# Wider spacing of POOL's fills between indirect DMAs, and one routing product moved by a visit, in a fused block of two routed FFNs and a linear attention

## The chip, the cores and the metric

One core of one Trainium2 chip. The metric is the device time of one execution in microseconds (us). The kernel is written out by hand for the five engines: TensorE (PE), VectorE (DVE), ScalarE (ACT), GpSimd (POOL) and SyncE (SP); each runs its own list of instructions in order and waits for the others through semaphores.

## The reference, cut to what matters

```python
x = x + 0.5 * ffn(layernorm(x), W1, b1, W2, b2, Wg, bg)      # x: 2 x 2048 x 128
x = x + attn(layernorm(x), Wq, Wk, Wv, proj)
x = x + 0.5 * ffn(layernorm(x), W1, b1, W2, b2, Wg, bg)

def ffn(x, ...):                  # 4 experts, 128 -> 512 -> 128
    idx = argmax(softmax(x @ Wg + bg))
    h = gelu(x @ W1[e] + b1[e]);  y = h @ W2[e] + b2[e]      # for every expert e
    return y of the expert idx, token by token
def attn(x, ...):                 # linear attention, 32 features
    q', k' = elu(x Wq' proj) + 1, elu(x Wk' proj) + 1
    return (q' @ (k'^T v)) / (sum(q') + 1e-8)
```

All data is float32. Only the expert that a token chose counts, so the kernel sorts the tokens by expert and sends each token through one expert.

## The kernel before, in words

The work has four phases: phase 0 and 1 are the first FFN of batch row 0 and row 1, phase 2 and 3 the second FFN of row 0 and row 1. The linear attention of a row lies beside the phases in between. A row has 2048 tokens, T = 16 tiles of 128 sorted tokens. As an expert's tokens end inside a tile, a phase takes V = 19 visits (16 tiles + 3 borders); a visit is one tile through one expert. The program counts visits s = 0 to 75 through all four phases; v is the visit within its phase.

One visit runs like this. PE computes `up(s)` (four float32 products into PSUM tile U, L959), ACT the gelu (L1144), PE `down(s)` (four products into DN, L970), and DVE's `finish(s)` (L721) adds the masked result into the tile of tokens. `up` runs three visits ahead of `down` (`UP_LEAD`). Beside that DVE normalises the tiles to come (`norm`, L697), PE turns them (`turn_in`, L950), ACT copies them (`copy_in`, L1138), and DVE adds the bias of the second layer (`residual`, L709). For each visit SP copies the expert's weights and bias, a slab of 322 KB, within the on-chip memory (L342), into one of seven buffers; the copy waits for the `residual` of the visit that last used the buffer.

POOL does the indirect DMAs. `gather(f, b, t)` (L433) fetches the 128 rows of tile t of batch row b, from the table of token numbers `src` that the routing computed; `scatter(b, t)` (L445) writes a finished tile to the output. Ahead of each of these that is not `second`, `rested` (L419) waits until the issue before is through and then fills a scratch tile `rest` with zeros: 512 columns by default, 256 (`columns=2 * P`) at the end. A call with `second=True` leaves out that wait and the fill. The order on POOL is written out by hand, visit by visit; `begun(s)` holds POOL back until the visit before has finished. In phase 2 POOL is held by `begun` up to visit 9 only (`FIRST1` = 10). From there on its list is: the 16 gathers of row 1, two in a visit's turn, then the scatters of row 0's tiles 6 to 15 (`DONE0` = 6), then those of row 1's tiles 0 to 15. A scatter waits for its tile's last `finish`; nothing else holds POOL in that list. Before the change each of the 16 gathers has a fill of 256 columns, and of the scatters every second one, up to tile 10 of row 1.

The routing of row 1's first FFN lies in phase 0 (`HOT0` = 5): DVE computes `route_hot` in visit 5, `route_slots` in visit 6, and in visit 7 `route_hots` (L645), three of the four groups of one-hot tiles `SL`; ACT makes the fourth group (L1166, L1169). `inverse` (L933) is 16 small bf16 products of PE, four a group, each group behind a wait for its `SL`; DVE's `route_src` makes `src` from it in visit 9. For this row alone `inverse` is cut in two: groups 0 and 1 at the end of PE's visit 8, groups 2 and 3 in visit 9 between `down(9)` and `up(12)`. For the later two routings it is one piece in that second place.

Of the kernel before, what the change touches and what calls it, by code (L numbers as in the profile page):

```python
# [16 lines left out]
def need(eng, stage, j):  # L17
    if j >= 0:
        eng.wait_ge(stage.sem, j + 1)
# [15 lines left out]
def build(nc, x, wq, wk, wv, proj, w1, b1, w2, b2, wg, bg, out):  # L35
# [3 lines left out]
    P = 128  # L39
    B, L, D = x.shape  # L40
# [26 lines left out]
    with ExitStack() as ctx:  # L67
# [127 lines left out]
        def ph_of(f, b):  # L195
            return 2 * f + b
# [4 lines left out]
        def row(f, b, t, lo=0, n=D):  # L201
            return g_rows(f, b)[:, t * RW + lo:t * RW + lo + n]
# [51 lines left out]
        def need_hots(eng, r, g):  # L254
            if g < hots_of(r):
                need(eng, rt["sl"], sum(hots_of(i) for i in range(r)) + g)
            else:
                need(eng, rt["sla"], far_hots(r, g))
# [17 lines left out]
        FIRST0, FIRST1 = HOT0 + 4, HOT1 + 4  # L276
# [87 lines left out]
        def _(eng):  # L364
# [49 lines left out]
            def rested(columns):  # L414

                k = next(count)
                need(eng, issued, k - 1)
                if k:
                    eng.memset(rest[:, 0:columns], 0.0)  # L419

            def gather(f, b, t, second=False, columns=4 * P):

                if second:
                    next(count)
                else:
                    rested(columns)
                if t == 0:
                    need(eng, rt["src"], ph_of(f, b))
                    if f == 0:
                        eng.wait_ge(s_rows0[b], 32)  # L430
                    else:
                        eng.wait_ge(s_rows1[b], 16 * NG)
                eng.indirect_dma_start(out=row(f, b, t, 0, RW), out_offset=None, in_=(rows0, rows1)[f][b],  # L433
                                       in_offset=bass.IndirectOffsetOnAxis(ap=src[f][b][:, t:t + 1], axis=0),
                                       engine_sem=issued.sem)\
                   .then_inc(s_gather[b][t], 16)

            def scatter(b, t, second=False, columns=4 * P):
                if second:
                    next(count)  # L440
                else:
                    rested(columns)
                need(eng, ffn["out"], ph_of(1, b) * V + t + NE - 1)
                index = G1[b][:, t * RW + D + 2:t * RW + D + 3].bitcast(i32)
                eng.indirect_dma_start(out=out_rows, out_offset=bass.IndirectOffsetOnAxis(ap=index, axis=0),  # L445
                                       in_=row(1, b, t), in_offset=None, engine_sem=issued.sem).then_inc(s_scatter, 16)

            def begun(s):
                need(eng, ffn["out"], s - 1)

            def attention_pow(ph, v):
                o = ph - 1
                if ph < B and v == V - 1:
                    pow_la(ph, NG - 1)
                if ph > 0 and v in (4, 5, 6):
                    pow_lb(o, v - 4)
                if ph > 0 and v == 6:
                    pow_lb(o, 3)
                if ph < B and v in VAR_AT[ph]:
                    pow_la(ph, VAR_AT[ph].index(v))  # L460

            def place_tiles(r):
                need(eng, rt["a1"], r)
                need(eng, rt["inv"], r - 1)
                eng.tensor_tensor(AV[:, :, 1, :], A1[:, :, :], lane_f[:, 0:T].unsqueeze(2).to_broadcast([P, T, T]), ALU.mult)\  # L465
                   .then_inc(s_av, 1)
# [1 line left out]
            EARLY0, NEXT0, NEXT1 = 8, V - FIRST0, V - FIRST1  # L468

            SCATTERS = {v: (v - 4,) for v in range(4, FIRST1)}  # L470
            DONE0, PAIRS1 = FIRST1 - 4, 10

            pow_front(0, 0)
            pow_front(0, 1)
# [28 lines left out]
            for v in range(V):  # L503
                s = 2 * V + v
                if v < FIRST1:
                    begun(s)
                for t in range(NEXT1 + 2 * v, min(NEXT1 + 2 * v + 2, T)):
                    gather(1, 0, t)
                attention_pow(2, v)
                for t in SCATTERS.get(v, ()):  # L510
                    scatter(0, t)
                if v == HOT1 + 1:
                    place_tiles(3)
                if FIRST1 <= v < FIRST1 + T // 2:
                    gather(1, 1, 2 * (v - FIRST1), columns=2 * P)
                    gather(1, 1, 2 * (v - FIRST1) + 1, columns=2 * P)
            for k, (b, t) in enumerate([(0, t) for t in range(DONE0, T)] + [(1, t) for t in range(T)]):
                scatter(b, t, second=(k % 2 == 1 or (b, t) > (1, PAIRS1)), columns=2 * P)
            eng.wait_ge(s_scatter, 16 * B * T)


# [366 lines left out]
        def _(eng):  # L888
# [37 lines left out]
            def inverse(ph, c_lo, c_hi):  # L926
                if c_lo == 0:
                    need(eng, rt["cb"], ph)
                    eng.wait_ge(s_av, 2 * ph + 2)
                for t in range(c_lo * GS, c_hi * GS):  # L930
                    if t % GS == 0:
                        need_hots(eng, ph, t // GS)
                    i = eng.matmul(S2[:, 0:2 * T], SL[:, t, :], AV[:, t, :, :].rearrange("p c t -> p (c t)"),  # L933
                                   start=(t == 0), stop=(t == T - 1))
                if c_hi == NG:
                    rt["inv"].done(i)
# [37 lines left out]
            def side_turn(b, g):  # L974
                k = b * NG + g
                need(eng, ffn["out"], b * V + g * GS + GS - 1 + NE - 1)
                if k == 0:
                    need(eng, rt["lgm"], 1)
                elif g == 0:
                    need(eng, lb["x2"], (b - 1) * NG + NG - 1)  # L980
                else:
                    need(eng, la["kq"], k - 1)
                for i in range(GS):
                    n = eng.transpose(S1[:, i * P:(i + 1) * P], row(0, b, g * GS + i), ident[:, :])  # L984
                sd["xT"].done(n)
# [25 lines left out]
            def la_q(b):  # L1011
                need(eng, la["z"], b)
                for g in range(NG):
                    i = eng.transpose(S1[:, g * P:(g + 1) * P], KQ[b][:, 1, g * P:(g + 1) * P], ident[:, :])
                la["qT"].done(i)

            def la_kv(b):
                need(eng, la["gts"], b)
                la["kv"].done(eng.matmul(S2[:, P:P + D + NE], GT[:, :], WvT[:, :], start=True, stop=True))
# [46 lines left out]
            for s in range(2 * B * V):  # L1066
                ph, v = divmod(s, V)
                hot_at = HOT0 if ph == 0 else HOT1
                o = ph - 1
                if ph in (1, 2) and v == 0:  # L1070
                    side_turn(o, NG - 1)
                down(s)
                if ph in (1, 2):
                    if v == 3:
                        la_kv(o)
                        la_q(o)
                    if v == 4:
                        lb_num(o, 1)
                    if v == 5:
                        lb_num(o, 3)  # L1080
                for ahead in groups_of(ph, v):
                    turn_in(*ahead)
                if ph in (1, 2):
                    if v == 0:
                        side_kq(o, NG - 1)
                    if v == 2:
                        la_sum(o, 2, 4)
                if ph < B + 1 and v == hot_at + 2:
                    counts(ph + 1)
                if ph in (1, 2) and v == hot_at + 4:  # L1090
                    inverse(ph + 1, 0, NG)
                if ph == 0 and v == hot_at + 4:
                    inverse(ph + 1, 2, 4)
                if s + UP_LEAD < 2 * B * V:
                    up(s + UP_LEAD)
                if (ahead := chunk_ahead(s, UP_LEAD + 1)):
                    load_visits(*ahead)
                if ph < B and v in TURNS:
                    side_turn(ph, TURNS.index(v))
                if ph < B and v - 1 in TURNS:  # L1100
                    side_kq(ph, TURNS.index(v - 1))
                if ph in (1, 2):
                    if v == 1:
                        la_sum(o, 0, 2)
                    if v == 2:
                        la_fold(o)
                    if v in (3, 4):
                        lb_num(o, 2 * (v - 3))
                if ph == 0 and v == hot_at + 3:
                    inverse(ph + 1, 0, 2)  # L1110


        @block.scalar
# [145 lines left out]
```

## Time and profile before

| | us |
|---|---|
| three timed runs | 247.31, 249.6, 250.7 (median 249.6) |
| the profiled execution | 246.61 |
| its span, first to last instruction | 244.9 |
| around the span | 1.7 |
| PE busy | 215.1 (88%) |
| POOL busy | 160.0 (65%) |
| DVE busy | 158.5 (65%) |
| ACT busy | 129.4 (53%) |

The table's engine rows are an account of busy time over the whole span, an average over stages. The views by stretch, and the idle time ahead of single instructions, tell where the time is set. PE's clock is granted by the chip in two levels (full, 2.4 GHz, shown as 1.00, and half, 1.2 GHz, shown as 0.50).

### The profile page before, as it was taken

To read this page: it belongs to the slowest core of one execution; us is meant where nothing else is said; L and a number is where in the kernel's file an instruction comes from. 1 tells how busy PE (TensorE), PEld (TensorE's weight loads), DVE (VectorE), ACT (ScalarE), POOL (GpSimd) and SP (SyncE) were. 2 spreads that over 40 slices of the span, in tenths; PEclk is the share of its full clock that TensorE was granted. 3 is DMA by queue.
4 is the path that set the end of the run, shared out by engine and by line. 5 is a ranking of instruction groups with operands and counts; after the bars stand their busy time and mean duration, and the time that the engine had idled before them with its cause. 6 is when DMAs were issued, how large, how long until landed. Compare 5 with 4: busy or idle time off the path is not lost. (4 is left out here: it accounts for less than half of the span.)

```text
span 244.9 us, 6365 instructions
## 1 busy us (share of the span) xinstructions
PE 215.1 (88%) x1786; PEld 201.7 (82%) x1786; DVE 158.5 (65%) x633; ACT 129.4 (53%) x410; POOL 160.0 (65%) x225
## 2 busy tenths in 40 slices
PE   8889999967999899998998999999949580999993
PEld 7879998957999888797997988789939470999993
DVE  3799635569489978999788898988721211344432
ACT  0645075726566597256756686267513322477660
POOL 7224889844538784551648788887888888255564
PEclk9999999995899999999999999999985978599999
DMA  4997378762335544275046534358274332355401
GB/s 98 338 372 248 111 262 301 269 221 78 122 126 185 181 152 145 90 285 221 16 158 230 188 90 149 138 212 302 84 231 154 104 122 86 128 185 199 153 32 43
DMA packets 22502, 41.69 MB, mean 170 GB/s; under 512 B 3635, under 2 KB 8643, under 8 KB 22470
## 3 DMA queue, kind: packets, MB, share of 16 engines
q1 hardware_dynamic: 18496, 34.24, 38.0%
q0 software_dynamic: 3072, 6.82, 10.8%
q8 instruction: 16, 0.26, 0.4%
q10 hardware_dynamic: 902, 0.23, 0.4%
q14 instruction: 16, 0.13, 0.2%
HBM read 9.41 MB, written 6.82 MB: 66 GB/s over the span
## 5 line engine op out<-in xcount | busy, mean ns | idle before, releaser
L1144 ACT ACTIVATE hT<-U,slab 128x128 f32<-128x128 f32 x304 | 86.4, 370 | 67.5 <-PE U L959 38.3
L959 PE MATMUL U<-hT_in,slab 128*128 (+1 forms) x608 | 86.5, 288 | 0.3
L970 PE MATMUL DN<-W,hT 128*128 (+1 forms) x608 | 85.5, 286 | 0.0
L959 PEld LDWEIGHTS U<-hT_in,slab 128*128 128x128 f32 x608 | 77.9, 201 | 2.3 <-issue 1.8
L970 PEld LDWEIGHTS DN<-W,hT 128*128 128x128 f32 x608 | 77.8, 201 | 0.6 <-issue 0.4
L433 POOL DMA_INDIRECT G<-rows,src x64 | 62.7, 980 | 14.5 <-issue 9.9
L721 DVE SCALAR_TENSOR_TENSOR G<-DN,mask,G 128x128 f32 (+1 forms) x76 | 26.5, 348 | 51.5 <-PE DN L970 27.6
L445 POOL DMA_INDIRECT out_dram<-G x32 | 31.6, 988 | 20.1 <-DVE G L721 15.5
L419 POOL MEMSET rest<- 128x512 f32 (+1 forms) x78 | 35.1, 450 | 8.9 <-DVE G L721 3.8
L950 PE MATMUL TR<-ident,xn 128*128 128x128 f32 x64 | 15.3, 291 | 14.3 <-issue 11.0
L1138 ACT ACTIVATE hT_in<-TR 128x128 f32<-128x128 f32 (+1 forms) x44 | 14.5, 330 | 25.1 <-PE TR L950 17.5
L697 DVE TENSOR_SCALAR xn<-G 128x128 f32<-128x128 f32 x64 | 22.5, 372 | 6.6 <-DMA G<-rows,src 5.5
L709 DVE SCALAR_TENSOR_TENSOR G<-slab,mask,G 128x128 f32 (+1 forms) x60 | 21.1, 351 | 6.2 <-DVE G L721 4.5
L950 PEld LDWEIGHTS TR<-ident,xn 128*128 128x128 f32 x64 | 8.6, 149 | 16.0 <-issue 16.0
L404 POOL TENSOR_TENSOR RS<-VE,neghalf 128x4 f32<-128x4 f32 x8 | 8.3, 1039 | 14.3 <-DVE VE L733 14.3
L891 PE MATMUL DN<-mean_w 128*128 128x128 f32 x104 | 14.4, 296 | 1.1 <-POOL mean_w L365 1.1
L891 PEld LDWEIGHTS DN<-mean_w 128*128 128x128 f32 x104 | 13.6, 210 | 1.1 <-POOL mean_w L365 1.1
L465 POOL TENSOR_TENSOR AV<-A,lane_f 128x256 bf16<-128x256 bf16 x4 | 3.3, 834 | 14.4 <-DVE A L640 14.4
L409 POOL TENSOR_TENSOR G<-VE,neghalf 128x4 f32<-128x4 f32 x8 | 8.3, 1065 | 4.7 <-DVE VE L791 4.6
L399 POOL TENSOR_TENSOR XR<-VE,neghalf 128x8 f32<-128x8 f32 x4 | 6.8, 1696 | 5.1 <-DVE VE L555 5.0
L726 DVE BATCH_NORM_STATS2 ST<-G 128x6 f32<-128x128 f32 x32 | 8.8, 287 | 1.8 <-issue 1.5
L645 DVE TENSOR_TENSOR SL<-slot_i,lane_b 128x512 bf16<-128x512 int32 x12 | 9.2, 818 | 0.0
(163 smaller groups left out, 220.3 us busy)
## 6 DMA issues: line engine op xcount, KB each, us to landing
slab<-W SPq DMA_DIRECT2D x76, 322.0 KB
rows<-XR SPq DMA_DIRECT2D x4, 576.0 KB, 5.8
rows<-G SPq DMA_DIRECT2D x8, 288.0 KB
X<-in_L_attn_x_dram SPq DMA_DIRECT2D x4, 256.0 KB, 6.5
XR<-in_L_attn_x_dram SPq DMA_DIRECT2D x2, 512.0 KB, 9.3
W<-in_L_ffn_W_dram SPq DMA_DIRECT2D x1, 1024.0 KB, 11.9
W<-in_L_ffn_W_dram SPq DMA_DIRECT2D x4, 256.0 KB, 5.9
G<-rows,src POOLq DMA_INDIRECT x64, 2.8
```

The lines of the kernel that those rows point to most:

```text
L419: eng.memset(rest[:, 0:columns], 0.0)
L433: eng.indirect_dma_start(out=row(f, b, t, 0, RW), out_offset=None, in_=(rows0, rows1)[f][b], in_offset=bass.IndirectOffsetOnAxis(ap=src[f] ...
L445: eng.indirect_dma_start(out=out_rows, out_offset=bass.IndirectOffsetOnAxis(ap=index, axis=0), in_=row(1, b, t), in_offset=None, engine_se ...
L697: ffn["norm"].done(eng.tensor_scalar(xn[k % NXN][:, :], row(f, b, t), row(f, b, t, D, 1), row(f, b, t, D + 1, 1), ALU.subtract, ALU.mult))
L709: ffn["res"].done(eng.scalar_tensor_tensor(out=r, in0=slab[s % NSLAB][:, F + NC:SW], scalar=mask[f][b][:, v:v + 1], in1=r, op0=ALU.mult, o ...
L721: ffn["out"].done(eng.scalar_tensor_tensor(out=r, in0=DN[s % 2][:, 0:D], scalar=mask[f][b][:, v:v + 1], in1=r, op0=ALU.mult, op1=ALU.add))
L891: eng.matmul(DN[0][:, 0:P], mean_w[:, :], mean_w[:, :], start=True, stop=True)
L950: last = eng.transpose(TR[:, i * P:(i + 1) * P], xn[k % NXN][:, :], ident[:, :])
L959: i = eng.matmul(U[s % 3][:, c * P:(c + 1) * P], slab[s % NSLAB][:, c * P:(c + 1) * P], hT_in[ph % 2][:, bass.ds(v * P - expert_at[s], P)] ...
L970: i = eng.matmul(DN[s % 2][:, 0:D], hT[s % NHT][:, c * P:(c + 1) * P], W2[:, bass.ds(expert_at[s] + c * NE * D, D)], start=(c == 0 and not ...
L1138: ffn["xTs"].done(eng.activation(hT_in[ph % 2][:, first * P:(first + n) * P], TR[:, 0:n * P], ACT.Copy))
L1144: i = eng.activation(hT[s % NHT][:, c * P:(c + 1) * P], U[s % 3][:, c * P:(c + 1) * P], ACT.Gelu, bias=slab[s % NSLAB][:, F + c:F + c + 1])
```

## The change

Three edits. The second gather of each pair in row 1's last 16 gathers is `second`, so there is one fill of 256 columns for two gathers. Of the scatters after them every third has a fill, and none from tile 4 of row 1 on (the list k runs through row 0's tiles 6 to 15 and then row 1's tiles; fills stand at k = 0, 3, 6, 9 and 12). And row 1's first `inverse` runs as one piece in visit 9.

```diff
@@ -468,7 +468,7 @@
-            DONE0, PAIRS1 = FIRST1 - 4, 10
+            DONE0, TRIPLES1 = FIRST1 - 4, 3
@@ -513,9 +513,9 @@
                 if FIRST1 <= v < FIRST1 + T // 2:
                     gather(1, 1, 2 * (v - FIRST1), columns=2 * P)
-                    gather(1, 1, 2 * (v - FIRST1) + 1, columns=2 * P)
+                    gather(1, 1, 2 * (v - FIRST1) + 1, second=True)
             for k, (b, t) in enumerate([(0, t) for t in range(DONE0, T)] + [(1, t) for t in range(T)]):
-                scatter(b, t, second=(k % 2 == 1 or (b, t) > (1, PAIRS1)), columns=2 * P)
+                scatter(b, t, second=(k % 3 > 0 or (b, t) > (1, TRIPLES1)), columns=2 * P)
@@ -1087,10 +1087,8 @@
-                if ph in (1, 2) and v == hot_at + 4:
+                if ph < B + 1 and v == hot_at + 4:
                     inverse(ph + 1, 0, NG)
-                if ph == 0 and v == hot_at + 4:
-                    inverse(ph + 1, 2, 4)
@@ -1106,8 +1104,6 @@
-                if ph == 0 and v == hot_at + 3:
-                    inverse(ph + 1, 0, 2)
```

## Rows read from the trace of the kernel before

**Rows 1.** The profile page, granted TensorE clock in 40 equal slices, tenths.

```profile
PEclk9999999995899999999999999999985978599999
```

**Rows 2.** Windows: start:end, length, each engine's busy us (instructions), clock, DMA share, GB/s.

```profile
141.00:155.00 14.00, 13.81 (x128) 11.82 (x128) 12.39 (x41) 9.65 (x29) 12.19 (x16) 1.00 0.36 110
...
146.00:176.00 30.00, 29.25 (x253) 26.05 (x242) 25.64 (x103) 18.04 (x61) 24.76 (x33) 1.00 0.50 174
...
177.00:199.40 22.40, 15.77 (x91) 14.30 (x89) 4.48 (x16) 6.53 (x23) 19.04 (x30) 0.77 0.52 166
199.40:211.00 11.60, 4.95 (x28) 4.38 (x29) 1.94 (x7) 1.79 (x7) 8.69 (x12) 0.79 0.29 104
```

**Rows 3.** Waits: engine, line, releaser, total us, times, longest ("remote": no known releaser).

```profile
ACT hT L1144 <- remote: 17.9, 6, 4.1
```

**Rows 4.** Timeline 166 to 192: start, us, engine, line, [idle before <-releaser].

```profile
175.75 1.06 PE L959 MATMUL U<-hT_in,slab 128*128 x8
...
180.27 1.14 ACT L1144 ACTIVATE hT<-U,slab 128x128 f32<-128x128 f32 x4 [4.07 <-remote]
...
182.44 0.35 DVE L721 SCALAR_TENSOR_TENSOR G<-DN,mask,G 128x128 f32 x1 [4.27 <-remote]
```

**Rows 5.** Timeline of DVE: `finish` of visits 51, 56, 58 and 75.

```profile
177.20 0.35 DVE L721 SCALAR_TENSOR_TENSOR G<-DN,mask,G 128x128 f32 x1
...
199.38 0.35 DVE L721 SCALAR_TENSOR_TENSOR G<-DN,mask,G 128x128 f32<-128x128 f32 x1 [4.24 <-PE DN L970]
...
211.00 0.35 DVE L721 SCALAR_TENSOR_TENSOR G<-DN,mask,G 128x128 f32 x1 [3.45 <-remote]
...
240.85 0.35 DVE L721 SCALAR_TENSOR_TENSOR G<-DN,mask,G 128x128 f32<-128x128 f32 x1 [0.54 <-PE DN L970]
```

**Rows 6.** Timeline of POOL, 160 to 245: gathers and scatters of the last list.

```profile
172.59 0.98 POOL L433 DMA_INDIRECT G<-rows,src  x1 [0.43 <-issue]
...
194.76 0.95 POOL L433 DMA_INDIRECT G<-rows,src  x1 [0.15 <-issue]
...
199.05 0.97 POOL L445 DMA_INDIRECT out_dram<-G  x1 [0.16 <-issue]
200.33 0.95 POOL L445 DMA_INDIRECT out_dram<-G  x1 [0.30 <-issue]
...
201.81 0.96 POOL L445 DMA_INDIRECT out_dram<-G  x1 [0.16 <-issue]
...
208.69 0.96 POOL L445 DMA_INDIRECT out_dram<-G  x1 [0.30 <-issue]
...
219.39 0.96 POOL L445 DMA_INDIRECT out_dram<-G  x1 [0.68 <-DVE G L721]
```

**Rows 7.** All fills of the kernel by their line: durations ns min/median/max.

```profile
L419 POOL MEMSET rest<- x78: 311/519/578, 24.1 to 233.6; 128x512 f32 x51, 128x256 f32 x27
```

**Rows 8.** Timeline of PE, 52 to 66: around visits 8 and 9 of phase 0.

```profile
52.95 1.15 PE L959 MATMUL U<-hT_in,slab 128*128 x8
56.51 0.27 PE L933 MATMUL S<-AV,SL 128*128 128x32 bf16 x4 [2.41 <-DVE SL L645]
...
57.23 2.07 PE L970 MATMUL DN<-W,hT 128*128 x8
...
59.35 2.05 PE L959 MATMUL U<-hT_in,slab 128*128 x8
...
62.05 1.47 PE L970 MATMUL DN<-W,hT 128*128 x8
```

**Rows 9.** Timeline 50 to 66, DVE and ACT around the same place.

```profile
55.03 0.35 DVE L721 SCALAR_TENSOR_TENSOR G<-DN,mask,G 128x128 f32 x1
...
55.29 2.28 DVE L645 TENSOR_TENSOR SL<-slot_i,lane_b 128x512 bf16<-128x512 int32 x3
...
57.49 0.36 ACT L1138 ACTIVATE hT_in<-TR 128x256 f32<-128x256 f32 x1
...
58.56 0.35 DVE L721 SCALAR_TENSOR_TENSOR G<-DN,mask,G 128x128 f32 x1
```

## The prediction

> **What bounds the kernel now.** I read the granted clock on the page first. It falls twice in the span [rows 1]: briefly in slices 10 and 11, and in most of 30 to 35. PE's clock falls after PE has stood idle, so these are the two places where something other than PE sets the pace. The windows say the same: from 146 to 176 PE is busy for 29.25 of 30 us, but for 15.77 of 22.4 from 177 to 199.4, at a mean clock of 0.77, and 4.95 of 11.6 after that [rows 2]. The chain of waits runs through PE almost alone before and after. So a microsecond saved on PE before 176 arrives at the end, and the slow stretch has its own rule.
>
> What the slow stretch waits for is in the timeline. PE runs `up(54)` at 175.75 for 1.06 us, so it is through at 176.8; ACT's gelu of it starts at 180.27, released by nothing that the profile can name [rows 4]. DVE's `finish(52)` starts at 182.44 after 4.27 us of such idleness. ACT alone loses 17.9 us in six such waits [rows 3]. PE has done the work; its signals arrive late, here by 3.5 us. Meanwhile POOL issues its last list without a pause: 16 gathers from 172.59 to 195.71, ten scatters to 209.65 [rows 6]. When POOL falls silent the lateness ends: at 211.00 `finish(58)` runs, and from there visits take (240.85 - 211.00) / 17 = 1.76 us [rows 5]. Within the stretch `finish` runs at 177.20 (visit 51), 199.38 (56) and 211.00 (58) [rows 5]: five visits of 4.4 us beside gathers with a fill each, then two of 5.8 us beside scatters with a fill for two. So the rarer the fills, the slower the visits, by two points only. Where fills are 512 wide, as from 141 to 155, POOL is busy for 12.19 of 14 us with gathers, and PE for 13.81 [rows 2]: no lateness there.
>
> **The fills.** A fill of 256 columns takes 0.311 us [rows 7], but removing one saves less: scatter to scatter takes 200.33 - 199.05 = 1.28 us without a fill and 201.81 - 200.33 = 1.48 with one [rows 6], so 0.20 us. Gathers with one are 22.17 / 15 = 1.48 apart, the same. Eight fills go from the gathers and one of five from row 0's scatters (k = 0, 3, 6, 9 remain). The busy list ends 9 x 0.20 = 1.8 us earlier, at 207.85; the gathers end at 194.1 in place of 195.71. Five more fills go from row 1's scatters, but there each scatter waits 0.68 us for `finish` after the fill [rows 6], so they cover nothing: 0; without that cover they would give 5 x 0.20 = 1.0.
>
> What PE does in the shortened list is the unknown. The last late signals come 211.00 - 209.65 = 1.35 us behind the list's end; the same lag gives 209.2. How fast visits go beside gathers in pairs no row shows; the bounds are 4.4 us (gathers with single fills) and 5.8 us (scatters in pairs). I take the middle, 5.1, since the issue is a gather, as in the one, and the fills are spaced as in the other. From 177.20: (194.1 - 177.2) / 5.1 = 3.3 visits. For scatters in threes the nearest row is scatters in pairs: (209.2 - 194.1) / 5.8 = 2.6. Together 5.9 visits where 7 were done by 211.00. The missing 1.1 are made up afterwards at 1.76: +1.9. The fills in all: -1.8 + 1.9 = +0.1.
>
> Nothing is late next on POOL: a gather without a fill issues 0.20 us earlier than it would, and no `norm` of this stretch waits for a gather. `second` only takes a wait away.
>
> **The inverse in one piece.** In visit 8 of phase 0 PE ends `up(11)` at 54.1 (52.95 + 1.15) and stands for 2.41 us until DVE's first `SL` group [rows 8]. `down(9)` is queued behind that; it starts at 57.23 and takes 2.07 us, where `up(11)` took 1.15, because the clock has gone to half. `up(12)` starts at 59.35 and also takes 2.05. With the change `down(9)` goes first. It needs `finish(7)`, which ends at 55.03 + 0.35 = 55.4 [rows 9], so PE waits 1.3 us in place of 2.41 and runs `down(9)` from 55.4 to about 56.4. Then the inverse follows DVE's groups as they come, the third at 55.29 + 2.28 = 57.57 [rows 9], and ends near 57.85, 1.5 us earlier than now. `up(12)` needs ACT's copy, which ends at 57.85 too [rows 9]. So `up(12)` starts at 57.9 in place of 59.35: 1.45 us won, with the clock as before. If the clock stays full, `up(12)` and the four turns behind it end near 59.3, and `down(10)`, whose `finish(8)` is done at 58.9 [rows 9], starts there in place of 62.05: 2.75 won. Less idle time ahead speaks for full, the pause left for half; I take the middle, 2.1. Eight products are moved past `down(9)` and none past a DMA; DVE makes `src` after `finish(9)` from an unbroken run of work, so the gathers that follow don't move. If DVE or gathers hold the next visits, the gain can be 0; a loss would need the inverse to be later, which the sum excludes. From 62 to 176 PE is nearly always busy (29.25 of the last 30 us [rows 2]), so the gain stays.
>
> **The sum.** On the profiled execution: 246.61 (span 244.9, and 1.7 around it) - 2.1 + 0.1 = 244.6. That execution is the fastest of the four known: the runs have a median of 249.6 and the mean of all four is 248.6. The slow stretch is where such a spread can come from. So I take the change, -2.0, from 248.6: 246.6. A measurement tells about 2% from no change, here 5 us.
>
> **Rivals.** *Signals pass with the fills.* Between 177.2 and 209.8 there are 18 fills for the 7 visits, 2.6 a visit, beside gathers and scatters alike in kind. With the change 10 are left: 10 / 2.6 = 3.9 visits, 3.1 short, +5.5. With -1.8 and -2.1 that is +1.6: 250.2, slower than before. It decides from fewer than 7 - 3.9 / 1.76 = 4.8 visits in the list on. For it: the step from 4.4 to 5.8 us, and no lateness where fills are 512 wide. Against it: the 5.8 rests on two visits. At its worst two visits pass: 5 x 1.76 - 3.9 = +4.9, 253.5.
>
> *The spacing doesn't matter*, only the traffic: 4.4 us a visit throughout. By 209.2 that makes 7.2 visits, so -0.4 - 1.8 - 2.1 = -4.3: 244.3. For it: beside the first four gathers with 256-wide fills PE was not late; lateness begins at 176.8, not with the fills. Against it: the 5.8. The Trainium skill would have it so ("SBUF — State Buffer", section "SBUF: two separate sides"): the engines' side of the memory and the DMA side don't contend, and only GpSimd and VectorE share a port, so closer DMAs would cost TensorE nothing. The rows disagree with it as far as PE's signals go [rows 3, 4], though they concern signals and not memory ports. Its far end, lateness gone, leaves POOL as the bound: 16 scatters of row 1 at 1.28 behind 207.85, some 15 us less; I give that 1 in 20.
>
> *The inverse gives nothing*, because the visits behind it wait for DVE or for gathers: 248.6 + 0.1 = 248.7. For it: DVE has no pause there. Against it: PE's busy share afterwards.
>
> **Chances.** Forecast 0.40 (its own range 244.5 to 249), signals with the fills 0.20, spacing without effect 0.30, inverse without gain 0.10. The range is 241 to 251.5: it leaves out the far end of the second rival and its better half's tail (together 0.1) and the worse part of the first (0.1). Faster than 244.6 (2% under the median): two thirds of the 0.30 and 0.1 of the forecast, so 0.30. Slower than 254.6: the worst of the first rival, 0.08. Within: 0.62.
>
> **What would show it.** Right: gathers in pairs 2.76 us apart; the list's end 35.3 us after its first gather; 5.5 to 6.5 visits finished in it; the gap of 2.41 us ahead of the inverse gone, `down(9)` ahead of it, `down(10)` 1.5 to 2.7 us earlier against `finish(7)`. Wrong: visits in the list at 1.8 us (lateness gone) or fewer than 4.8 of them, a list that grows longer because something else holds POOL, or an inverse gain that is gone by phase 1.

## The result and the profile after

| | before | after |
|---|---|---|
| timed runs, ten each | median 248.1 us (243.98 to 250.7) | median 249.59 us (248.39 to 251.36) |
| profiled execution | 246.61 us | 248.78 us |
| its span | 244.9 us | 247.0 us |

The comparison gives a ratio of 1.016 with a 95% interval of 1.0095 to 1.0224. It leaves out, as disturbed, runs more than 1.5% above the fastest of their kernel, which takes away six of the ten runs of before; the two medians alone stand at 249.59 / 248.1 = 1.006. Either way the change gained nothing; whether it lost more than 2% stays open. Forecast were 246.6 us, with 241 to 251.5 as the range.

The page's row of the granted clock, and below it the waits (engine, line, releaser, total us, times, longest). Lines have moved by four: gelu is L1140 now.

```profile
PEclk9999999997999999999999999999977575999999
```

```profile
DVE G L721 <- remote: 25.3, 4, 9.0
...
ACT hT L1140 <- remote: 21.7, 3, 8.2
```

Beside [rows 1] the dip at slices 10 and 11 is all but gone; the late one is shorter and deeper. The waits without a known releaser are fewer and longer: ACT had six of at most 4.1 us [rows 3], now three of up to 8.2.

The windows of the slow stretch (columns as in [rows 2]):

```profile
175.00:192.20 17.20, 6.75 (x42) 6.16 (x41) 2.01 (x6) 3.43 (x12) 14.06 (x19) 0.80 0.49 152
192.20:203.70 11.50, 3.65 (x17) 3.46 (x17) 0.96 (x3) 0.28 (x2) 7.74 (x10) 0.65 0.22 75
203.70:215.00 11.30, 9.85 (x69) 9.71 (x70) 4.77 (x16) 7.35 (x29) 3.31 (x4) 0.75 0.36 136
215.00:243.00 28.00, 27.96 (x251) 27.77 (x249) 12.85 (x40) 18.14 (x63) 13.79 (x15) 1.00 0.37 138
```

PE works for 10.4 of the 28.7 us up to 203.7, where it worked for 15.77 of 22.4 before [rows 2]. From 215 on it is the bound again. Why it stands is in the timeline of 174 to 196:

```profile
175.07 1.15 PE L970 MATMUL DN<-W,hT 128*128 x8
...
176.06 1.06 PE L959 MATMUL U<-hT_in,slab 128*128 x8
...
178.04 0.35 DVE L721 SCALAR_TENSOR_TENSOR G<-DN,mask,G 128x128 f32 x1 [2.47 <-remote]
178.53 1.15 PE L970 MATMUL DN<-W,hT 128*128 x8 [1.41 <-issue]
...
185.24 0.35 DVE L721 SCALAR_TENSOR_TENSOR G<-DN,mask,G 128x128 f32 x1 [6.23 <-remote]
...
185.51 0.34 DVE L697 TENSOR_SCALAR xn<-G 128x128 f32<-128x128 f32 x1
...
185.90 0.47 PE L950 MATMUL TR<-ident,xn 128*128 128x128 f32 x1 [6.22 <-issue]
...
187.88 1.55 PE L970 MATMUL DN<-W,hT 128*128 x8
...
190.94 1.14 ACT L1140 ACTIVATE hT<-U,slab 128x128 f32<-128x128 f32 x4 [7.43 <-remote]
...
195.22 0.35 DVE L721 SCALAR_TENSOR_TENSOR G<-DN,mask,G 128x128 f32 x1 [9.00 <-remote]
```

Each `down(s)` waits for `finish(s - 2)`, so the one at 178.53, behind `finish(51)`, is `down(53)`, and the one at 175.07 is `down(52)`. `down(52)` ends at 175.07 + 1.15 = 176.22, and DVE takes it up at 185.24, 9.0 us later. `down(53)` ends at 179.68, its `finish` starts at 195.22, 15.5 us later. `up(55)` ends at 177.12, ACT's gelu of it starts at 190.94, 13.8 us later. (From 210 on, where nothing is late, 0.03 to 0.04 us lie between.) In between PE stands, since its next turn needs a `norm` that DVE runs after that `finish`. DVE's own signal is quick: the `norm` ends at 185.85, and PE's turn starts at 185.90. The next two `finish` start at 203.79 and 204.76, so three visits take (203.79 - 178.04) / 3 = 8.6 us each.

POOL in the same stretch, 160 to 245:

```profile
170.81 0.99 POOL L433 DMA_INDIRECT G<-rows,src  x1 [0.43 <-issue]
...
173.59 0.96 POOL L433 DMA_INDIRECT G<-rows,src  x1 [0.15 <-issue]
...
191.22 0.95 POOL L433 DMA_INDIRECT G<-rows,src  x1 [0.30 <-issue]
192.70 1.01 POOL L445 DMA_INDIRECT out_dram<-G  x1 [0.16 <-issue]
...
200.81 0.97 POOL L445 DMA_INDIRECT out_dram<-G  x1 [0.16 <-issue]
204.42 1.07 POOL L445 DMA_INDIRECT out_dram<-G  x1 [2.64 <-DVE G L721]
...
209.93 0.97 POOL L445 DMA_INDIRECT out_dram<-G  x1 [2.80 <-DVE G L721]
```

The first gather comes 1.8 us earlier than before [rows 6], and the 16 gathers are (191.22 - 170.81) / 15 = 1.36 us apart. Then something new: the scatter of row 0's tile 13 stands 2.64 us at 204.42, and that of tile 15 stands 2.80 us. They wait for their tiles' last `finish`, which PE's late visits have not reached. So POOL falls silent at 200.81 + 0.97 = 201.8, and about 2 us later the held signals are through.

Visits 8 and 9 of phase 0, where the other part of the change is (`finish(7)`, then PE):

```profile
55.42 0.35 DVE L721 SCALAR_TENSOR_TENSOR G<-DN,mask,G 128x128 f32 x1
...
55.91 2.07 PE L970 MATMUL DN<-W,hT 128*128 x8 [1.41 <-DVE G L721]
...
57.77 0.64 PE L933 MATMUL S<-AV,SL 128*128 128x32 bf16 x16
...
58.49 1.48 PE L959 MATMUL U<-hT_in,slab 128*128 x8
...
60.24 1.06 PE L970 MATMUL DN<-W,hT 128*128 x8
```

`down(9)` goes first, the idle 2.41 us [rows 8] are 1.41, and `down(10)` starts at 60.24 in place of 62.05.

### The profile page after: what moved, and what is told of

It is laid out like the page before. It is cut to its first block, busy times and chain, and to the rows that moved or that the text cites. A ratio compares the mean times of both kernels' runs of the same rounds, so it can differ in the third digit from the quotient of the medians.

```text
span 247.0 us, 6351 instructions
## 1 busy us (share of the span) xinstructions
PE 211.5 (86%) x1786; PEld 198.7 (80%) x1786; DVE 158.3 (64%) x633; ACT 129.7 (53%) x410; POOL 155.6 (63%) x211
## 4 chain that ended last, share of the span: by engine, by line
PE 23%; POOL 19%; another core or an unknown queue 10%; issue 10%; DVE 9%; DMA 2%; ACT 2%; DVEq 1%; POOLq 0%
PE U L959 11%; PE DN L970 10%; POOL G L433 8%; POOL rest L419 5%; POOL RS L404 3%; DMA G<-rows,src 2%; POOL out_dram L445 2%; ACT hT L1140 2%; POOL G L409 2%; DVE ST L788 1%; DVE SL L645 1%; DVE G L721 1%; PE TR L950 1%; DVE G L785 1%
## 5 line engine op out<-in xcount | busy, mean ns | idle before, releaser
L1140 ACT ACTIVATE hT<-U,slab 128x128 f32<-128x128 f32 x304 | 86.8, 371 | 71.5 <-PE U L959 40.6
L970 PE MATMUL DN<-W,hT 128*128 (+1 forms) x608 | 84.4, 284 | 3.0 <-DVE G L721 1.4
L959 PE MATMUL U<-hT_in,slab 128*128 (+1 forms) x608 | 85.0, 284 | 0.4
L970 PEld LDWEIGHTS DN<-W,hT 128*128 128x128 f32 x608 | 76.7, 198 | 4.3 <-issue 4.2
L959 PEld LDWEIGHTS U<-hT_in,slab 128*128 128x128 f32 x608 | 76.8, 198 | 2.3 <-issue 1.7
L419 POOL MEMSET rest<- 128x512 f32 (+1 forms) x64 | 30.9, 484 | 7.8 <-DVE G L721 3.4
L950 PEld LDWEIGHTS TR<-ident,xn 128*128 128x128 f32 x64 | 8.6, 148 | 21.2 <-issue 13.8
L891 PEld LDWEIGHTS DN<-mean_w 128*128 128x128 f32 x104 | 13.6, 210 | 1.1 <-POOL mean_w L365 1.1
```

Source lines behind the costliest of these rows:

```text
L891: eng.matmul(DN[0][:, 0:P], mean_w[:, :], mean_w[:, :], start=True, stop=True)
L950: last = eng.transpose(TR[:, i * P:(i + 1) * P], xn[k % NXN][:, :], ident[:, :])
L959: i = eng.matmul(U[s % 3][:, c * P:(c + 1) * P], slab[s % NSLAB][:, c * P:(c + 1) * P], hT_in[ph % 2][:, bass.ds(v * P - expert_at[s], P)] ...
L970: i = eng.matmul(DN[s % 2][:, 0:D], hT[s % NHT][:, c * P:(c + 1) * P], W2[:, bass.ds(expert_at[s] + c * NE * D, D)], start=(c == 0 and not ...
L1140: i = eng.activation(hT[s % NHT][:, c * P:(c + 1) * P], U[s % 3][:, c * P:(c + 1) * P], ACT.Gelu, bias=slab[s % NSLAB][:, F + c:F + c + 1])
```

## The experiments

The theory after these views: PE has done its work, but what it signals arrives late while POOL issues indirect DMAs closely, and the closer they stand the later. The rivals: fills themselves let signals through; the slab copies' traffic, which resumes at about 176, holds them back; each issue needs a gap of its own, whatever the mean.

**One part of the change alone.** First the inverse in one piece, with POOL's list of before; then POOL's list of the change, with the inverse of before.

```diff
-                if ph in (1, 2) and v == hot_at + 4:
+                if ph < B + 1 and v == hot_at + 4:
                     inverse(ph + 1, 0, NG)
...
```

> The kernel before with only the inverse in one piece. If the gain of 2.2 us seen at down(10) reaches the end: about 2 us under before, 246. If the dense POOL list gives it back, because the list only starts earlier and the lateness is the same: no change, 248.

249.08 us against 249.66, ratio 1.0016 (0.9962 to 1.007). A gain of 2 us, 0.992, lies outside the interval. DVE's timeline of this kernel:

```profile
178.15 0.35 DVE L721 SCALAR_TENSOR_TENSOR G<-DN,mask,G 128x128 f32 x1 [2.50 <-remote]
...
208.22 0.35 DVE L721 SCALAR_TENSOR_TENSOR G<-DN,mask,G 128x128 f32<-128x128 f32 x1 [5.72 <-PE DN L970]
```

Five visits in 30.07 us, 6.0 each, where the profiled execution of before took (211.00 - 177.20) / 7 = 4.8 [rows 5] beside the same list on POOL. The gain was there at 174 and was lost in the list. Whether the inverse has a hand in the slower pace, or two executions differ so much by themselves, one profile each cannot tell.

```diff
-                    gather(1, 1, 2 * (v - FIRST1) + 1, columns=2 * P)
+                    gather(1, 1, 2 * (v - FIRST1) + 1, second=True)
...
-                scatter(b, t, second=(k % 2 == 1 or (b, t) > (1, PAIRS1)), columns=2 * P)
+                scatter(b, t, second=(k % 3 > 0 or (b, t) > (1, TRIPLES1)), columns=2 * P)
```

> The kernel before with only the rarer fills. Signals pass with the fills (2.6 fills a visit in both traces): about 3.5 to 4 us over before, 252, with visits of 7 to 10 us beside the list. If the fills are harmless and the moved inverse made the change slow: 248, no change.

251.09 us, ratio 1.0105 (1.0043 to 1.0168): the fewer fills alone lose. Its `finish` of visits 50 to 53 start at 178.23, 184.91, 194.19 and 206.34, 9.4 us a visit.

**The list with wide fills.** The changed kernel with a fill of 512 columns ahead of every gather of the list and every scatter up to tile 3 of row 1, none behind that.

```diff
-                    gather(1, 1, 2 * (v - FIRST1), columns=2 * P)
-                    gather(1, 1, 2 * (v - FIRST1) + 1, second=True)
+                    gather(1, 1, 2 * (v - FIRST1))
+                    gather(1, 1, 2 * (v - FIRST1) + 1)
...
-                scatter(b, t, second=(k % 3 > 0 or (b, t) > (1, TRIPLES1)), columns=2 * P)
+                scatter(b, t, second=(b, t) > (1, TRIPLES1))
```

> The changed kernel with a fill of 512 columns ahead of every gather of row 1 and every scatter up to row 1's tile 3, none after. Signals pass with the fills, and a wide one lets all through: visits of about 1.8 us beside the list, no wait released by an unknown; the end is then POOL's own: 16 gathers at 1.7, 14 scatters at 1.7, 12 at 1.28 from 170.8 on, about 237 us, near 240 in all. If the lateness comes from the traffic beside the list and not from its fills: visits stay at 4 us or more and the longer list costs 5 us, 254.

240.42 us (240.1 to 241.36), ratio 0.9701 (0.9648 to 0.9753): 3% faster than before, with more fills. The clock on its page, its waits without a releaser, a piece of POOL's list and its end, and DVE's last `finish`:

```profile
PEclk9999999999999999999999999999999999999755
```

```profile
DVE G L721 <- remote: 1.4, 1, 1.4
```

```profile
173.86 0.53 POOL L419 MEMSET rest<- 128x512 f32 x1
174.53 0.95 POOL L433 DMA_INDIRECT G<-rows,src  x1 [0.15 <-issue]
...
176.22 0.95 POOL L433 DMA_INDIRECT G<-rows,src  x1 [0.15 <-issue]
...
221.81 0.96 POOL L445 DMA_INDIRECT out_dram<-G  x1 [0.30 <-issue]
...
235.73 0.96 POOL L445 DMA_INDIRECT out_dram<-G  x1 [0.30 <-issue]
```

```profile
220.41 0.35 DVE L721 SCALAR_TENSOR_TENSOR G<-DN,mask,G 128x128 f32<-128x128 f32 x1 [0.54 <-PE DN L970]
```

At 1.70 us from issue to issue one unnamed wait is left in the whole span, PE runs at full clock, and the last visit is done at 220.41 where before it was 240.85 [rows 5]. The end belongs to POOL now: scatters 1.27 apart without a pause until 235.73. The four runs lie within 1.3 us; the thirteen of before beside them spread over 4.9.

**No fills at all** in the list of the changed kernel.

```diff
-                    gather(1, 1, 2 * (v - FIRST1), columns=2 * P)
+                    gather(1, 1, 2 * (v - FIRST1), second=True)
...
-                scatter(b, t, second=(k % 3 > 0 or (b, t) > (1, TRIPLES1)), columns=2 * P)
+                scatter(b, t, second=True)
```

> The changed kernel without any fill in the last list. Signals pass with the fills: hardly any visit finishes until a scatter of row 0 has to wait for one, so waits of 10 us and more released by an unknown, and some 252 to 258. If only the spacing in time counts: issues 1.27 apart in place of 1.36, visits slightly slower than in the changed kernel, 250 to 251.

248.96 us in one execution. Its longest wait, DVE's timeline, and POOL's where it stops:

```profile
ACT hT L1140 <- remote: 27.3, 2, 21.5
```

```profile
172.96 0.35 DVE L721 SCALAR_TENSOR_TENSOR G<-DN,mask,G 128x128 f32 x1 [1.49 <-PE DN L970]
...
190.30 0.35 DVE L721 SCALAR_TENSOR_TENSOR G<-DN,mask,G 128x128 f32 x1 [13.93 <-remote]
...
200.18 0.35 DVE L721 SCALAR_TENSOR_TENSOR G<-DN,mask,G 128x128 f32 x1 [8.89 <-remote]
```

```profile
195.23 0.96 POOL L445 DMA_INDIRECT out_dram<-G  x1 [0.30 <-issue]
200.81 0.96 POOL L445 DMA_INDIRECT out_dram<-G  x1 [4.62 <-DVE G L721]
```

The signals stuck as foretold, two visits in 27.2 us, but the time did not rise to 252 or more. POOL's list meets a tile that isn't finished at 196.2 and stops for 4.62 us, and the signals come. That bounds the loss here: a denser list runs into its own brake sooner. It also says that a visit can pass without any fill, so fills are not what carries signals.

**The inverse again, with wide fills**: the kernel with wide fills, its inverse cut in two as before.

> The kernel with 512-wide fills (240.4) with the inverse cut in two again, as in the kernel before. If the inverse's 2 us were won and only given back to the dense list: the list, which sets the end here, starts about 1.8 us later, 242.2. If the moved inverse gains nothing that lasts: 240.4.

243.24 us (242.77 to 243.65), ratio to before 0.98 (0.9747 to 0.9852), against 240.42 with the inverse in one piece: 2.8 us, or 2.5 by the two ratios, whose intervals just touch. The first gather of the list starts at 174.63 instead of 171.10, the last scatter at 239.28 instead of 235.73. That the inverse made this is not shown: `up(11)`, which runs ahead of it, is 2.8 us later already (first this kernel, then the one with the inverse in one piece):

```profile
55.62 1.15 PE L959 MATMUL U<-hT_in,slab 128*128 x8
```

```profile
52.82 1.15 PE L959 MATMUL U<-hT_in,slab 128*128 x8
```

From `up(11)` to the first gather of the list, the three profiles with the inverse in two take 118.5 to 119.6 us, the nine with it in one piece 116.1 to 119.4: in the mean 119.1 and 117.8, so about 1.3 us, with single executions overlapping. Nor is the lateness gone in this kernel: DVE and ACT lose 13.2 us in nine unnamed waits, with the same loose list.

**How wide?** 384 columns in place of 512 (0.42 us a fill instead of 0.53).

> The same with 384 columns in each of the 30 fills of the list, about 0.42 us in place of 0.53. If such a fill still lets all signals through: 30 x 0.11 = 3.3 us less, 237.1, and visits of about 1.8 us. If the width needed lies above it: waits released by an unknown come back and visits take 3 us or more, 242 to 248.

241.79 us (239.5 to 244.42), ratio 0.9748 (0.9622 to 0.9873). At 1.59 us from issue to issue some lateness is back: ACT loses 11.0 us in eight unnamed waits. While the fills last, fifteen visits from 174.66 to 212.84 take 2.5 us each. Behind the last fill scatters stand 1.27 us apart, and there one visit alone takes 225.06 - 218.52 = 6.5 us:

```profile
225.06 0.35 DVE L721 SCALAR_TENSOR_TENSOR G<-DN,mask,G 128x128 f32 x1 [5.56 <-remote]
```

`second` also leaves out the wait for the issue before. That wait stands ahead of every gather in before (256 columns, 4.4 us a visit), here (2.5) and with 512 columns (2.0), so that wait alone isn't what helps; the width counts. The four runs spread over 4.9 us. The best of them, the profiled one, is 0.6 us below the best with 512 columns; the others don't keep that.

**Few wide gaps or many?** A fill of 512 columns ahead of every second issue:

```diff
-                    gather(1, 1, 2 * (v - FIRST1) + 1)
+                    gather(1, 1, 2 * (v - FIRST1) + 1, second=True)
...
-                scatter(b, t, second=(b, t) > (1, TRIPLES1))
+                scatter(b, t, second=(k % 2 == 1 or (b, t) > (1, TRIPLES1)))
```

> The changed kernel with its one fill for two gathers 512 wide, and one such fill for two scatters up to row 1's tile 3. Issues are then 1.48 us apart in the mean, as in the kernel before with its 256 columns each. If a wide fill lets all through that has gathered: visits of 2 to 3 us, 238 to 243. If the mean spacing of the issues counts: visits of 4.4 to 6 us as before, 248 to 250.

247.98 us (245.79 to 250.32), ratio 0.9926 (0.9867 to 0.9984). The mean spacing is 1.48 us, that of before's gathers, and the visits take about what they took there: six from 180.63 to 210.37, 5.0 each, beside 4.4.

Then one fill of 2048 columns ahead of every fourth issue:

```diff
-        warm, rest = sb("warm", [P, 1]), sb("rest", [P, 4 * P])
+        warm, rest = sb("warm", [P, 1]), sb("rest", [P, 16 * P])
...
-                    gather(1, 1, 2 * (v - FIRST1))
-                    gather(1, 1, 2 * (v - FIRST1) + 1)
+                    gather(1, 1, 2 * (v - FIRST1), second=v % 2 > 0, columns=16 * P)
+                    gather(1, 1, 2 * (v - FIRST1) + 1, second=True)
...
-                scatter(b, t, second=(b, t) > (1, TRIPLES1))
+                scatter(b, t, second=(k % 4 > 0 or (b, t) > (1, TRIPLES1)), columns=16 * P)
```

> One fill of 2048 columns before every fourth issue of the list. By the two widths seen (0.31 us for 256, 0.53 for 512) it takes about 1.85 us, so four issues take 6.75 us, 1.69 on average as with 512 columns before each. If the mean spacing sets the pace of PE's signals: visits at 1.8 us, about 241 us. If each issue needs its own gap: in the three gaps without a fill the spacing is 1.25 us, at which signals all but stop, and each long gap lets about one visit through; visits take 4 to 7 us, 246 to 250 us.

244.8 us (244.55 to 245.24), ratio 0.9776 (0.9712 to 0.984): between the two expectations. POOL's long fills, and DVE's timeline:

```profile
184.45 1.80 POOL L419 MEMSET rest<- 128x2048 f32 x1
...
191.17 1.80 POOL L419 MEMSET rest<- 128x2048 f32 x1
...
197.89 1.80 POOL L419 MEMSET rest<- 128x2048 f32 x1
```

```profile
185.64 0.35 DVE L721 SCALAR_TENSOR_TENSOR G<-DN,mask,G 128x128 f32 x1 [4.57 <-remote]
186.61 0.35 DVE L721 SCALAR_TENSOR_TENSOR G<-DN,mask,G 128x128 f32 x1
190.38 0.35 DVE L721 SCALAR_TENSOR_TENSOR G<-DN,mask,G 128x128 f32<-128x128 f32 x1 [2.90 <-issue]
192.42 0.35 DVE L721 SCALAR_TENSOR_TENSOR G<-DN,mask,G 128x128 f32<-128x128 f32 x1 [1.07 <-PE DN L970]
194.17 0.35 DVE L721 SCALAR_TENSOR_TENSOR G<-DN,mask,G 128x128 f32 x1 [0.72 <-DVE G L709]
199.19 0.35 DVE L721 SCALAR_TENSOR_TENSOR G<-DN,mask,G 128x128 f32 x1 [3.90 <-PE DN L970]
```

Here one sees the signals pass. `finish` comes at 185.64 and 186.61, 1.2 us into the first of these fills and just behind it; at 192.42 in the second and at 194.17 behind it; at 199.19 in the third. Between the gaps one more passes, or none. Seventeen visits from 177.21 to 224.41 take 2.8 us each: the mean spacing sets most of the pace, but gaps gathered in one place serve worse than the same time spread out (2.0 to 2.3 us with 512 columns before each issue). The times say so less firmly: ratios of 0.9776 and 0.9701, with intervals that overlap.

**Time or writes?** The wide fills written on one partition instead of 128 (`rest[0:1, 0:columns]`).

> The kernel with 512-wide fills, but each fill of the list on one partition of 128. If the time without an issue is what lets the signals through: as with all partitions, about 240, no waits released by an unknown. If the fill's writes themselves do it: as without fills, 248 to 250, with such waits of 10 us and more.

A fill takes 0.51 us, as long as the full one, and the time is 241.05 us in one execution. Four unnamed waits are left, 5.5 us in all, where none was expected; a visit takes 2.2 us. So the time in which POOL issues nothing helps, not what it writes.

**The slab copies' traffic.** The changed kernel, with the copies of visits 57 on cut to 64 columns of the slab. This leaves out most weights and the biases of row 1's second FFN.

```diff
+                sw = SW if s < 3 * V else 64
-                eng.dma_start(slab[k][:, :], W1[:, bass.ds(offs[s], SW)]).then_inc(s_slab[k], 16)
+                eng.dma_start(slab[k][:, 0:sw], W1[:, bass.ds(offs[s], sw)]).then_inc(s_slab[k], 16)
```

> The changed kernel with its POOL list as it is, but SP's slab copies of row 1's second FFN (visits 57 on) carry 64 columns of each slab, so most weights and the biases of those visits are left out. Lateness began when these copies resumed (about 176). If it is the copies' traffic meeting the issues that holds the signals back: visits go at PE's pace beside the list, which then ends without stops, about 236 to 241 us. If the issues alone do it: visits of 7 to 10 us as before, 247 to 250 us.

250.9 us in one execution. Its windows, and `finish` in DVE's timeline (L722 here):

```profile
175.00:194.00 19.00, 6.94 (x46) 6.25 (x46) 3.87 (x15) 2.29 (x8) 15.39 (x22) 0.70 0.26 62
```

```profile
192.66 0.35 DVE L722 SCALAR_TENSOR_TENSOR G<-DN,mask,G 128x128 f32 x1 [9.08 <-remote]
204.79 0.35 DVE L722 SCALAR_TENSOR_TENSOR G<-DN,mask,G 128x128 f32 x1 [11.15 <-remote]
```

The DMA engines are at 0.26 instead of 0.49, they move 62 GB/s instead of 152, and the lateness is the same: visits of 9.4 us. The copies' traffic isn't the cause; the issues, with the transfers that they start, are enough.

All runs together, from `finish` to `finish` inside the list:

| mean us from issue to issue | kernel | us a visit (visits) |
|---|---|---|
| 1.25 | no fills | 13.6 (2) |
| 1.36 | the change | 8.6 (3) |
| 1.36 | the change's list, old inverse | 9.4 (3) |
| 1.36 | the change, small copies | 9.4 (3) |
| 1.38 | before, scatters | 5.8 (2) |
| 1.38 | before with the new inverse, scatters | 6.5 (2) |
| 1.48 | before, gathers | 4.4 (5) |
| 1.48 | before with the new inverse, gathers | 5.7 (3) |
| 1.48 | 512 columns, every second | 5.0 (6) |
| 1.59 | 384 columns | 2.5 (15) |
| 1.69 | 2048 columns, every fourth | 2.8 (17) |
| 1.70 | 512 columns | 2.0 (15) |
| 1.70 | 512 columns on one partition | 2.2 (15) |
| 1.70 | 512 columns, old inverse | 2.3 (15) |

But for the gathered gaps the order is plain; the steps are not even: 1.36 and 1.38 are nearly the same spacing, with 8.6 to 9.4 us beside the one and 5.8 to 6.5 beside the other. The rows at 1.38 are two visits each, beside scatters, and the last of them came as the list ran out; whether gathers delay more than scatters do, no run here tells apart.

## Why the prediction was wrong

*The inverse* held near its place. `down(10)` stands 60.24 - 55.42 = 4.82 us behind `finish(7)` instead of 62.05 - 55.03 = 7.02 [rows 8, 9]: 2.2 us won where 2.1 were forecast. The 2.1 was the middle of two bounds, and that it fits so well is luck: `down(9)` took 2.07 us, half clock, where about 1.0 was forecast, and `up(12)` 1.48, between 1.15 and 2.05. What failed is "so the gain stays": 1.8 us of it are seen at the list's first gather in this execution, about 1.3 in the mean of all profiles, and none at the end beside a dense list. The 2.8 us with wide fills can't be put down to it, as said there.

*The fills' own time* held: a pair of gathers takes 2.72 us, 2.76 were forecast.

*The pace of the visits* is the step that failed: 5.1 us beside gathers in pairs and 5.8 beside scatters in threes; measured are 7.2 and 10.0 beside the one and 8.6 beside the other. The 5.1 was the middle of 4.4, from gathers 1.48 us apart, and 5.8, from scatters (1.28 + 1.48) / 2 = 1.38 apart. Gathers in pairs are 1.36 apart: by "the rarer the fills, the slower" they belonged at 5.8 or beyond, not halfway to it, and the 5.8 itself, two visits at the list's end, was too low for them.

So the fills, forecast at +0.1 us, cost more: alone they came to a ratio of 1.0105, about 2.6 us.

*"Nothing is late next on POOL"* failed as well. Row 0's last scatters waited for visits that had not come, 2.64 and 2.80 us, so the list ended at 209.93 + 0.97 = 210.9, 40.1 us behind its first gather instead of 35.3.

In sum: the forecast had visit 51 + 5.9 = 56.9 done at 209.2, in before's time, and 2.1 us earlier by the inverse. It was visit 56 that finished at 209.30: 0.9 visits at 1.76 and 2.1 us make 3.7. From there the nineteen visits took (243.00 - 209.30) / 19 = 1.77 us instead of 1.76, some 0.3 more. That is about the 248.78 - 244.6 = 4.2 us by which the profiled execution missed.

*The rivals.* "Signals pass with the fills" gave 250.2 us and 2.6 fills a visit. Measured are 249.59 us and 8 fills for the three visits 52 to 54, 2.7 each. Its size was right, at a chance of 0.20. Its reason isn't: visits pass without a fill, and fills on one partition do about as well as full ones; what counts is the time without an issue. Its worst end, 253.5 us, did not come, since the list brakes itself; the 0.08 for slower than 254.6 had been given to that end, which its own sum puts below. "The spacing doesn't matter" is refuted by the table. The Trainium skill's sentence that stood beside it ("SBUF — State Buffer", section "SBUF: two separate sides") is not: with the copies' traffic taken away the lateness stayed, so nothing here shows memory traffic slowing TensorE (the indirect DMAs' own transfers were in every run); the rule just doesn't reach the signals. The far end of that rival, lateness gone and POOL as the bound, was given 1 in 20 for a denser list; a looser list brought it. "The inverse gives nothing" came true at the end, in the main for another reason than the one given: the list of before took back what had reached it.

## What to carry to other kernels

Where an engine's idle time has no releaser and its producer's record ended microseconds before, look at what GpSimd issues at that time, and read the pace of the stretch against the mean time from one issue to the next. A spacer's own time on GpSimd is not its price: here 0.34 us more between issues (1.70 instead of 1.36) gave a list that is longer on POOL and a kernel that is 9 us faster. A gain upstream of such a stretch can be lost in it (the inverse alone came to a ratio of 1.0016), so try a change on both versions before dropping it.

## What the runs showed of the hardware

While GpSimd issued indirect DMAs of 128 rows 1.25 us apart, ACT waited up to 21.5 us for products that PE's records show as done. All unnamed waits of the list are for tiles that PE makes (U, DN and TR). With 0.45 us more between the issues they fell from 50.1 us to 1.4, to 5.5 (fills on one partition) and to 13.2 (old inverse). DVE's signals were not late in the same stretch: PE started 0.05 us behind the `norm` that it waited for, and without fills a scatter 0.28 us behind its `finish` (200.18 + 0.35 to 200.81). A fill's time does not hang on its partitions: 0.51 us for 1 x 512, 0.53 for 128 x 512.

What stays open: where the signals are held. The profile models the ends of matmuls, so it can't tell a late signal from a late last product. Whether the issue itself delays them or the transfer that it starts, no run tells apart. The spread of the times isn't explained either: before spreads over 3.4 to 6.7 us in its four series of runs and the kernel with wide fills over 1.3, but the changed kernel, with longer waits than before, over 3.0 only.
